# Three blocks of a graph kernel end without a drain of POOL's queue

## The edit

Each of the three `Block()` calls, one in `build` (routing and experts), one in `setup_phase` and one in `edge_phase`, gets `no_gpsimd_drain=True`. With it the end of the block has no drain instruction for GpSimd's (POOL's) queue. The waits on semaphores in the streams are unchanged.

```diff
@@ build
         s_plan = sem("p_step")
-        block = ctx.enter_context(nc.Block())
+        block = ctx.enter_context(nc.Block(no_gpsimd_drain=True))
```

## What the kernel has to compute

```
xn = layernorm(x)
x  = x + gnn(xn, src, dst, edge_weight) + mix(xn)   # per edge: w * (xn @ Wl)[dst] summed into src; linear attention with a gate
x  = x + ffn(layernorm(x))                          # 8 experts, the best 2 per node, weighted by a softmax
```

## The kernel as it stood

| what | value |
|---|---|
| time, median of 3 runs | 4440.56 us (4439.3 to 4442.55) |
| time of the profiled execution | 4440.14 us |
| span of the profile | 4438.4 us |
| PE busy | 3363.8 us (76%) |
| POOL busy | 3119.9 us (70%) |
| VectorE (DVE) busy | 2503.2 us (56%) |
| ACT busy | 1684.5 us (38%) |
| share of the 16 DMA engines' span, queue q0 (software_dynamic) | 48.2% |

### Profiler output for the unedited kernel

The page is one execution under the profiler, slowest core; times in us unless marked ns, Lnnn a source line. Parts: engine busy times, 40 slices in busy tenths (PEclk is TensorE's granted clock), DMA queues, the critical chain, the costliest instruction groups (busy, mean ns, idle before and its releaser), DMA issues. The chain is left out here.

```text
span 4438.4 us, 85365 instructions
## 1 busy us (share of the span) xinstructions
PE 3363.8 (76%) x16472; PEld 2807.3 (63%) x16629; DVE 2503.2 (56%) x11386; ACT 1684.5 (38%) x3095; POOL 3119.9 (70%) x2088
## 2 busy tenths in 40 slices
PE   1466666666676667878888888788758869999998
PEld 1355555555555555666666666666557758888887
DVE  3577777665555556666666666666558862222222
ACT  1233333344444443444444444444312224444443
POOL 0488888888888888888888888888845544444444
PEclk7788778788888888888888888888779989999999
DMA  9888888877777777777777777777689965565554
GB/s 374 244 148 154 150 148 148 158 117 117 117 109 115 116 113 116 102 107 109 107 102 107 108 107 102 107 109 106 85 224 284 282 201 143 140 144 141 142 140 114
DMA packets 587717, 638.95 MB, mean 144 GB/s; under 512 B 60524, under 2 KB 550852, under 8 KB 585986
## 3 DMA queue, kind: packets, MB, share of 16 engines
q0 software_dynamic: 279264, 269.84, 48.2%
q1 hardware_dynamic: 261722, 273.19, 20.8%
q10 hardware_dynamic: 46664, 95.18, 5.8%
HBM read 249.82 MB, written 390.09 MB: 144 GB/s over the span
## 5 line engine op out<-in xcount | busy, mean ns | idle before, releaser
L823 POOL DMA_INDIRECT agg<-msg,sidx x1664 | 2584.0, 1553 | 665.7 <-issue 406.7
L1127 PE MATMUL bank<-rows,Cmat 128*128 x3328 | 1029.4, 451 | 170.7 <-ACT msg L1320 111.0
L1320 ACT COPY msg<-bank 128x512 f32<-128x512 f32 x832 | 486.3, 585 | 1488.1 <-DMA agg<-msg,sidx 1213.8
L1127 PEld LDWEIGHTS bank<-rows,Cmat 128*128 128x128 f32 x3328 | 702.7, 225 | 349.4 <-issue 254.8
L878 DVE SCALAR_TENSOR_TENSOR sidx<-seen_sum,trash,srcf 128x4 int32<-128x4 f32 x416 | 92.9, 223 | 1016.5 <-DMA agg<-msg,sidx 1011.1
L2093 POOL DMA_INDIRECT out_dram<-x_y,x_node x210 | 325.5, 1550 | 466.3 <-DMA out_dram<-x_y,x_node 357.6
L1111 PE MATMUL bank<-Emat,pick 128*128 128x128 f32 x3328 | 530.6, 312 | 128.0 <-DVE seen L865 112.2
L861 DVE TENSOR_SCALAR Emat<-bank,srcf,wtf 128x128 f32<-128x128 f32 x1664 | 565.1, 400 | 0.0
L1111 PEld LDWEIGHTS bank<-Emat,pick 128*128 128x128 f32 x3328 | 519.4, 227 | 41.6 <-issue 17.1
L865 DVE SCALAR_TENSOR_TENSOR seen<-bank,srcf,prior 128x128 f32<-128x128 f32 x1664 | 479.9, 343 | 0.0
L853 DVE TENSOR_SCALAR pick<-iotaf,locf 128x128 f32<-128x128 f32 x1664 | 388.2, 315 | 13.2 <-issue 12.6
(11 more groups left out here) (245 smaller groups left out, 4133.3 us busy)
## 6 DMA issues: line engine op xcount, KB each, us to landing
x_w<-in_L_ffn_W_dram SPq DMA_DIRECT2D x105, 512.0 KB, 4.1
agg<-expert_rows ACTq DMA_DIRECT2D x12, 4224.0 KB, 62.4
r_agg<-agg SPq DMA_DIRECT2D x196, 256.0 KB
x_zin<-table SPq DMA_DIRECT2D x105, 259.0 KB, 4.0
window_raw<-in_x_dram SPq DMA_DIRECT2D x208, 128.0 KB
agg<-msg,sidx POOLq DMA_INDIRECT x1664
xn_rows<-n_xn ACTq DMA_DIRECT2D x49, 256.0 KB
xn_turned<-n_xnT ACTq DMA_DIRECT2D x49, 256.0 KB
```

The source lines that it names most:

```text
L823: pool.indirect_dma_start(scratch["agg"][r][:, :], bass.IndirectOffsetOnAxis(ap=sidx[:, j:j + 1], axis=0), msg[:, j % (2 * BATCH), :], Non ...
L1127: mm = nc.tensor.matmul(M[p][:, (q % 2) * D:(q % 2 + 1) * D], Cmat[:, b % 2, q, :], rows[:, bass.ds(slot, 1), :], start=True, stop=True)
L1320: nc.scalar.copy(msg[:, at:at + 2, :].rearrange("p q c -> p (q c)"), M[p][:, :]).then_inc(s_msg, 1)
```

## A guess before measuring

It took POOL's 1664 edge-stage scatters (2584.0 us), then TensorE's chain, to bound the kernel, with the change acting only at three closes. Their gains, about 0.8 us off 4440.56, gave 4439.8 us, between 4434 and 4444.5.

## Timing with the edit

The kernel needs nearly the same time, 0.13% less.

The changed kernel took 4433.63 us (median of 22 executions, 4429.97 to 4436.71) against 4439.38 us for the kernel before, run beside it: a ratio of 0.9987, 95% interval 0.9981 to 0.9993. That is 5.75 us less. One of the 22 executions of the kernel before took 15660.16 us and is not in the ratio. Its profiled execution took 4432.27 us, with a span of 4430.6 us. PE was busy 3395.1 us, VectorE 2498.3 us and POOL 3117.7 us, with POOL again at 70% of the span.

A forecast was written before the change was run, and what follows sets the result against it.

The forecast's parts named there:

- First close: End of the setup block, from ACT's last copy to VectorE's first memset 0.43 us later: gain between 0 and 0.2 us.
- Second close: End of the edge stage, POOL idle 3.75 us after its last scatter into agg: gain 0 to 0.3 us.
- let the landing fill the whole gap: Edge stage's end: landings alone can fill POOL's 3.75 us idle, as a last-stage scatter awaiting a landing sat idle 3.81 us.
- Third close: Kernel's end, 5.94 us after the last output scatter: landing wait keeps about 3.8, about 2.1 left; gain 0 to 1.5 us.
- The strongest way to the other side: Edge stage: each of 102 loop turns 0.1 us longer, close unchanged, near 4451 us; slower by over 0.2% given 0.05.

## Afterwards

### Why the prediction was right and wrong

The main cause of the 5.75 us is POOL's drain at the end of the third block: it held the end of the kernel for 4.2 us after everything else was done, and without it these are gone. Another 1.0 us comes from the drain at the end of the second block.

The prediction said that the change acts only where a block closes, that the loops stay as they are, and that the move stays under 0.2%. As far as the runs show, that held: the edge stage's scatter kept its mean of 1553 ns, and the kernel went from 4439.38 to 4433.63 us, 0.13% less (0.07% to 0.19%). In one profile of each kernel the third block also took 4.7 us less between its first memset and its last scatter and the edge stage's last scatter came 2.1 us later; whether that is the change or the spread of the executions is open.

The predicted 4439.8 us with a floor of 4434 was too high, because the drain was priced too low at two of the three closes: the forecast gain was 0.8 us, the measured one 5.75. The other 1.2 us of the miss are the kernel before, which took 4439.38 us in this comparison and 4440.56 in the time that the forecast started from. The forecast's own bounds add up to 0 to 2.0 us, with a middle of 1.0 and not 0.8, so its floor of 4434 was not worked out from its terms.

First close, predicted 0 to 0.2 us: no gain is seen; from ACT's last copy to VectorE's first memset it is 0.50 us, 0.43 before. POOL's drain there took 1.23 us from 2.8 us on, and the block closed near 63.6 us.

Second close, predicted 0 to 0.3 us: 1.0 us. POOL's idle time between its last scatter and its next work fell from 3.75 to 2.75 us. The step that failed was to let the landing fill the whole gap: in the kernel before a DRAIN of 1.09 us stood behind the named waits and ahead of the next block, and the landing took the 2.2 us before it.

Third close, predicted 0 to 1.5 us: 4.2 us, the main cause. The tail, from the last scatter's start to the end of the span, fell from 7.49 to 3.26 us. With the third block alone left undrained the kernel took 4435.75 us against 4438.73 us and that tail was 3.30 us; with the third block alone drained it took 4437.31 us and the tail was 7.51 us. The term mis-sized is the one that gave the landing 3.8 of the 5.94 us after the last scatter's end. That 3.8 us was an idle time of POOL in the running expert stage, taken for the latency of the last landing. In the kernel before an output scatter took 4.5 us from issue to landing at the median of all 210; the two behind 4428 us took 2.7:

```profile
out_dram<-x_y,x_node POOLq DMA_INDIRECT x210, 4.5
...
out_dram<-x_y,x_node POOLq DMA_INDIRECT x2, 2.7
```

Why landings take longer in the running stage was not tested. At the close SP had all landings 1.2 us after the last scatter's end, and POOL's drain held the block for 5.74 us. Running beside the landing, the drain hid about 1.5 us of itself (5.74 - 4.2) and exposed 4.2.

Why it lasts 5.74 us is a second point, on which a first theory fell too. It is not the scatters in flight: with POOL waiting for every landing by name first, the drain still took 5.73 us. It is not the place: a second drain straight behind a first took 0.04 us. It is not the time passed since the drain before: 0.206 us after 9 us as after 21 us. It is the scatters issued since the last drain: with drains put in between, behind 2, 12, 40 and 58 output scatters it took 0.206, 1.022, 3.308 and about 4.8 us, 82 to 83 ns each. Larger lots cost less than in proportion, 5.39 us for 206 and 1.09 us for the 1664 of the edge stage, so the count alone doesn't give the price; why is open.

The strongest way to the other side, loop turns 0.1 us longer and 4451 us, did not come: issue mean and idle time of the edge scatters stayed at 1553 ns and 666 to 668 us.

### What to carry to other kernels

Look up the DRAIN rows at every block's close before you price a close: busy time leaves them out, and the idle time that they make is put down to the engine's sequencer: at the second close the 1.09 us of the DRAIN are part of the 3.75 us idle <-POOLq L451. In this kernel, where named waits cover the landings, POOL's drain added only time: 1.0 us of its 1.1 us at the second close and 4.2 us of its 5.7 at the third. It stood behind 1664 scatters at the one and 406 at the other, so its length has to be read at each close and not carried over from another.

Don't carry an idle time or a landing's latency from a running loop to a close: read it at the close itself, from the branch of the engine that waits there for the landing. Behind the last scatter's end it was 1.2 us at the third close (SP) instead of 3.8, and 2.2 us at the second (POOL).

### What the runs showed of the hardware

POOL's drain takes time when nothing is in flight: 7.4 us behind 196 landed scatters into the table, 0.04 us when repeated at once. For small lots its price was 82 to 84 ns per scatter: 2 to 58 scatters into the output, 16 into the accumulators. With no scatter issued at all, in the setup block, it ended at 4.03 us, 0.05 us behind POOL's last instruction (3.70 + 0.28 = 3.98). A DRAIN row can begin before the engine's last scatter does (4429.7 against 4430.91, the row 8.47 us long, of which 5.74 us lie behind that scatter's end), so the row's length is an upper bound on the drain; its end is what counts.
